# Two transformer layers on one core: VectorE's sums of squares of the next group's second tile are issued one slot earlier

**Trace summary.** The page is one execution under the profiler, slowest core; times in us unless marked ns, Lnnn a source line. Parts: engine busy times, 40 slices in busy tenths (PEclk is TensorE's granted clock), DMA queues, the critical chain, the costliest instruction groups (busy, mean ns, idle before and its releaser), DMA issues.

```text
span 2126.6 us, 36552 instructions
## 1 busy us (share of the span) xinstructions
PE 1874.5 (88%) x12941; PEld 1401.4 (66%) x12941; DVE 1513.1 (71%) x3745; ACT 1185.5 (56%) x2726; POOL 992.4 (47%) x781
## 2 busy tenths in 40 slices
PE   5569999999994899999999999988999999999997
PEld 4444444444433687777877878777787777877776
DVE  2677888777776676867768668686776867768674
ACT  0544545534352657566566665765656566575662
POOL 0324454656482544435444344543644545455461
PEclk7668999999997899999999999999999999999998
DMA  4100000101212000000000001111101000010000
GB/s 135 37 28 28 1 20 16 43 26 33 92 61 91 7 16 25 19 17 21 19 22 16 16 21 40 52 52 29 34 16 31 29 25 26 18 31 27 27 19 23
DMA packets 84023, 68.58 MB, mean 32 GB/s; under 512 B 10957, under 2 KB 79869, under 8 KB 83841
## 3 DMA queue, kind: packets, MB, share of 16 engines
q1 hardware_dynamic: 83841, 66.25, 10.0%
HBM read 45.22 MB, written 16.81 MB: 29 GB/s over the span
## 4 chain that ended last, share of the span: by engine, by line
PE 48%; DVE 28%; ACT 9%; issue 9%; POOL 2%; DMA 1%; SPq 0%; DVEq 0%; ACTq 0%; POOLq 0%
ACT share_x L1437 4%; PE bank_A L260 4%; PE bank_A L262 3%; PE bank_A L261 3%; PE ps_O L584 3%; PE bank_P L260 3%; PE ps_S L557 3%; DVE share_x L1623 3%; PE bank_A L1275 3%; PE bank_O L1298 2%; PE bank_P L262 2%; PE bank_P L261 2%; DVE share_k_lo L1688 2%; PE bank_T L1286 2%; DVE mxr L797 2%
## 5 line engine op out<-in xcount | busy, mean ns | idle before, releaser
L1845 POOL TENSOR_TENSOR share_x<-share_x,l_rinv 128x512 f32<-128x512 f32 (+1 forms) x256 | 250.8, 1001 | 339.1 <-DVE l_rinv L1631 339.0
L1833 POOL TENSOR_TENSOR l_t<-share_qk,share_v 128x512 f32<-128x512 f32 x128 | 179.0, 1420 | 378.7 <-DVE l_ss L1590 376.0
L1437 ACT ACTIVATE share_x<-share_x,l_nb 128x256 f32<-128x256 f32 (+1 forms) x512 | 248.1, 487 | 79.7 <-DVE l_nb L1623 79.4
L260 PE MATMUL bank_A<-share_q_hi,l_w_hi 128*114 128x256 f32 (+1 forms) x768 | 220.5, 287 | 3.1 <-DVE share_q_lo L1668 1.4
L262 PE MATMUL bank_A<-share_q_hi,l_w_lo 128*114 128x256 f32 (+1 forms) x768 | 216.0, 281 | 0.0
L261 PE MATMUL bank_A<-share_q_lo,l_w_hi 128*114 128x256 f32 (+1 forms) x768 | 215.9, 281 | 0.0
L1623 DVE CUSTOM_DVE_ANT_0 share_x<-bank_A,share_scr 128x256 f32<-128x256 f32 (+1 forms) x512 | 177.2, 400 | 37.4 <-PE bank_A L1275 37.0
L666 ACT ACTIVATE pr<-ps_S 128x1024 f32<-128x1024 f32 x128 | 130.8, 1024 | 126.2 <-PE ps_S L560 125.3
L1286 PE MATMUL bank_T<-ident,share_x 128*128 128x128 f32 x960 | 152.3, 290 | 47.2 <-POOL share_x L1845 35.4
L797 DVE TENSOR_REDUCE mxr<-ps_M 128x2 f32<-128x1024 f32 x128 | 154.8, 1210 | 39.3 <-PE ps_M L571 38.5
L946 POOL TENSOR_TENSOR acc<-acc,pr 128x1024 f32<-128x1024 f32 x64 | 157.6, 2462 | 48.0 <-ACT pr L666 43.6
(11 more groups left out here) (271 smaller groups left out, 5116.7 us busy)
## 6 DMA issues: line engine op xcount, KB each, us to landing
share_v<-x_layers SPq DMA_DIRECT2D x64, 128.0 KB, 2.4
share_x<-in_x SPq DMA_DIRECT2D x8, 512.0 KB, 3.8
base_rows<-share_x SPq DMA_DIRECT2D x16, 256.0 KB, 2.1
x_layers<-share_x SPq DMA_DIRECT2D x16, 256.0 KB, 2.1
share_v<-x_layers SPq DMA_DIRECT2D x64, 64.0 KB, 2.1
x_layers<-l_yb SPq DMA_DIRECT2D x32, 128.0 KB, 1.8
share_m<-base_rows SPq DMA_DIRECT2D x32, 128.0 KB, 2.6
out<-l_yb SPq DMA_DIRECT2D x32, 128.0 KB, 1.7
```

The source lines that it names most:

```text
L260: pe.matmul(out, a_hi, b_hi, start=(start and k == 0), stop=False)
L1437: eng.activation(row, row, ACT.Exp, bias=nb[:, R % SS, e:e + 1], scale=-1.0, accum_out=rsum[:, R % SS, e:e + 1]).then_inc(ex_ready, 1)
L1833: eng.tensor_tensor(dst[:, :, :, lo:lo + H2], src[:, :, :, hi:hi + H2], table[:, :, 1, lo:lo + H2].unsqueeze(2).to_broadcast([P, 2, LH, H2 ...
L1845: eng.tensor_tensor(row, row, rinv[:, R % SS, :].unsqueeze(2).to_broadcast([P, 2, P * windows(n)]), ALU.mult).then_inc(pn_ready, 1)
```

**Starting point.**

| | before |
|---|---|
| median of 3 runs (lowest, highest) | 2131.66 us (2125.36, 2134.8) |
| the profiled execution's own time | 2128.36 us |
| its span | 2126.6 us |
| granted TensorE clock, mean | 0.948 |
| TensorE matmuls busy | 1874.5 us (88%) |
| VectorE busy | 1513.1 us (71%) |
| ScalarE busy | 1185.5 us (56%) |
| GpSimd busy | 992.4 us (47%) |
| chain that ended last | PE 48%, DVE 28%, ACT 9%, issue 9%, POOL 2%, DMA 1% |

**Computes.**

```python
def _layer(x, wqkv, qs, ksc, wo, lg, lb, w1, b1, w2, b2):
    h = shift_token(x)              # second half of the features comes from the token before
    q, k, v = split(h @ wqkv)
    q = l2norm(q) * qs              # per head: needs the sum of squares of 64 elements
    k = l2norm(k) * ksc
    q, k = rotary_xpos(q, k)
    o = local_attention(q, k, v)    # window of 128 tokens and the one before
    x = x + o @ wo
    h = shift_token(x)
    mu = h.mean(-1, keepdims=True)
    var = h.var(-1, keepdims=True)
    h = (h - mu) / jnp.sqrt(var + 1e-05) * lg + lb
    a, g = jnp.split(h @ w1 + b1, 2, axis=-1)
    x = x + (a * gelu(g)) @ w2 + b2
    return x
```

**Patch.** In groups 0 to 14 the sums of squares of the next group's second unit are issued by VectorE in slot 5, ahead of the moments of the group's third tile. Before, they were the last of VectorE's instructions in slot 6, behind `up_out`, `u_split` and the residual of the fourth tile. Only the start-up pass (g = -1) keeps them in slot 6. The number of instructions, their shapes and the other engines' programs are as they were.

```diff
                     if g >= 0:
                         if k == 5:
+                            if ahead:
+                                sums(following + 1)
                             moments(first + 2)
                         if k == 6:
                             residual(first + 3)
...
-                    if k in (3, 6, 11, 13) and ahead:
+                    if (k in (3, 11, 13) or k == 6 and g < 0) and ahead:
                         sums(following + k // 3 - 1)
```

**Outcome.** Run time went down by 1.1%.

The changed kernel takes 2105.9 us (median of 4 runs, 2104.5 to 2111.0) against 2130.0 us before (4 runs, one more than in the table above): a ratio of 0.9891, 95% interval 0.9862 to 0.992, so 24 us less, faster by 1.1%. The span of its profiled execution is 2105.0 us, 21.6 us shorter.

The account below looks back on a forecast made before the run. The prediction took TensorE to set the pace, with a 0.99 us gap to win in each of 15 groups, 15 us. It summed 2131.7 - 14 = 2118 us, with 2108 to 2131 us in 8 cases of 10.

Parts of the forecast that it names:

- the reduction would go into VectorE's idle time: VectorE, slot 5: the 1.21 us reduction moves into a 2.14 us DMA wait, putting off the third tile's moments by 0.7 us.
- GpSimd's rotation would start some 3 us sooner: GpSimd's rotation starts at 1285.5 instead of 1288.59 us, over by 1290.7, so the 2.22 us split takes a fraction.
- an earlier split would be held up instead: VectorE: an earlier split, off the critical chain, is held up by GpSimd instead; no size given.
- The moments of the fourth tile "up to 1.6 us sooner": VectorE, behind the split at 1291.75: the fourth tile's moments come up to 1.6 us sooner.
- TensorE can win only its own gap: TensorE in slot 9 waits 0.99 us for the second layer norm; the gain is that gap per group, 15 us altogether.
- 15 groups: The 0.99 us gap of TensorE was taken to be won in each of the 15 groups.
- The total: Whole kernel: 2131.7 - 14 = 2118 us; faster by over 0.5% given a chance of 0.62.
- The way to the slower side: Displaced rotation delays the split before the fourth tile's residual and the shift's DMA: 0.5 us more gap per group, 2139 us; slower 0.06.

**Why the prediction was right in its mechanism and wrong in its size.**

The main cause of the measured outcome: VectorE's second-layer-norm chain is no longer held up by GpSimd's rotation. GpSimd may start the rotation of the next group's second unit as soon as the moved reduction is done, and the change lets it start 3.0 us sooner. Before the change the subtraction that splits the third hidden tile (both inputs in SBUF) took 2.22 us because GpSimd's cosine multiplication of 2.40 us ran beside it; after it the same subtraction, at the same place in the group, takes 0.41 us, the moments of the fourth tile start 1.70 us sooner, and TensorE loses its standstill in slots 9 and 10, 13.1 us in the eight groups of the first layer or 1.64 us in each. Moving the reduction's own 1.21 us of VectorE work is worth nothing by itself, as two comparisons show. When GpSimd's rotation was held back to its old time in the changed kernel, it took 2126.9 us against 2128.1 us of the kernel before, no difference beyond the noise; when the rotation was cut to some tenths of a microsecond, the kernels with the old and with the new place of the reduction took 2098.7 and 2099.1 us.

Point by point, with times in a group counted from the start of its first pair of transposes:

- That the reduction would go into VectorE's idle time and delay the third tile's moments by 0.7 us without cost: right. It starts behind ScalarE's squares, and the moments start 0.62 us later in the group (+10.60 instead of +9.98 us).
- That GpSimd's rotation would start some 3 us sooner and leave the split of slot 8 free: right, +10.83 instead of +13.83 us, and 0.41 instead of 2.22 us.
- That an earlier split would be held up instead, off the chain: right, the split of slot 7 takes 2.26 us instead of 1.41 us, and VectorE's next instruction of the feed-forward chain (`up_out` of slot 8, the product of a hidden tile with its gate) starts at the same time in the group as before (+16.58 and +16.59 us).
- The moments of the fourth tile "up to 1.6 us sooner": right but for 0.1 us, 1.70 us.
- "TensorE can win only its own gap: 0.99 us in each of the 15 groups": this step failed. The term, TensorE's standstill in each group, was mis-sized: 0.99 us in the sum, 1.64 us measured on average over the first layer's eight groups. One group of the first layer shows where it comes from, if TensorE is counted from start to start instead of by its listed idle time. The second pair of transposes begins 1.16 us sooner in the group: it started 1.28 us behind the matmul before it and now 0.12 us, as unbroken matmuls of this size do, while the idle column counts from that matmul's modelled end. Behind the standstill the first matmuls follow each other more slowly, which is 0.07 us. And there is a second, smaller standstill that has no idle entry of its own: the first matmul of slot 10 starts at 1300.12 us, 0.53 us behind the last of slot 9, where unbroken ones keep 0.24 us. In the program it waits for the split of the transposed tile, which ends at 1299.22 + 0.76 = 1299.98 us. ScalarE's copy ahead of that split sits in its queue behind a copy that waits for VectorE's `up_out`, which VectorE runs only after the late layer norm. When the norm comes sooner, all of this goes: 0.29 us, 0.07 us in the first matmul behind it and another 0.07 us in the rest of slot 10. Together 1.16 + 0.07 + 0.29 + 0.14 = 1.66 us in this group.
- "15 groups": in 14. In the first group of the second layer TensorE waits for the norm 4.50 us before and 4.71 us after the change, a wait that the forecast counted as one of 0.99 us. There GpSimd's rotation stands behind other work of GpSimd, starts at +17.37 us in both kernels and holds up the norm's own small instructions (one took 2.33 us instead of 0.18 us).
- The total: 14 us forecast (the sum took off 14 where its own term gives 15, without a reason), 24 us measured. At 1.64 us in each of 14 groups the change would give 23 us, but that this comes so near to 24 is in part luck. The two profiled executions differ by 21.6 us: 13.1 us in the first layer, 5.9 us in the seven groups of the second, and 2.7 us ahead of the layers' first group and behind the start of their last, where the change alters nothing. In the second layer six groups gave between 0.4 and 1.8 us each and its first lost 1.5 us. The granted clock differs there: the group that gave 0.4 us ran at 0.96 against 0.98 before, the one that gave 1.8 us at 1.00 against 0.96. How much of the spread is the clock stays open.
- The way to the slower side, a residual delayed behind a held split and a DMA that comes late, did not occur, but a run shows it. With the reduction put behind the third tile's moments, 1.17 us later, the residual came 1.38 us later in the group than before the change, the fourth moments waited 1.01 us for the DMA, and the kernel took 2121.5 us against 2128.1 us, some 6.5 us of gain. There it ate gain and did not turn it round.

The two engines' behaviour is what the Trainium skill states on the page "SBUF — State Buffer", section "Who interferes with whom": a VectorE instruction with two SBUF inputs contends with a GpSimd instruction that reads SBUF, by an exclusive lock and not by sharing. This case's traces agree: the split ends 0.28 us after the multiplication that ran beside it (1291.75 + 2.22 against 1291.29 + 2.40), and `up_out`, with one input in PSUM, takes 0.48 us beside the same multiplication, as in the groups' other slots. That it is a port that is locked no run here shows.

**What to carry to other kernels.**

When an instruction of one engine takes five times its usual time, look at what ran beside it on the other, and ask which earlier signal sets the start of that work: moving the signal can be worth more than moving work. The sum of held-up time did not rank these kernels: busy time of the splits was 174.3 us before, 165.3 after, and 163.5 us in the kernel with the rotation held back, which was as slow as before. What matters is which of them has the critical chain, or a DMA, behind it. And size a standstill of TensorE by start-to-start times over everything that resumes late behind it, not by the idle entry of its first matmul.

**What the runs showed of the hardware that was not expected.**

The length of the hold goes by when the two instructions meet. The hold is recorded as busy time of the VectorE instruction, with no idle entry and no releaser beside it. A split of 0.41 us took 0.60, 0.74, 0.80, 1.42, 2.22, 2.26 or 2.44 us, according to how much of GpSimd's multiplication (1.3 us each for the sine halves, 2.4 us for the cosine) was left when it came up. Nor are only large instructions with two inputs in SBUF held: in the first group of the second layer a TENSOR_SCALAR with one SBUF input of 34 columns took 2.33 us instead of 0.18, and ended 0.05 us behind the cosine multiplication beside it. GpSimd pays little in return: where a split came between two of its multiplications, the next was recorded with some 0.2 us more, as in the kernel with the sums behind the moments:

```profile
1279.63 1.49 POOL L1835 TENSOR_TENSOR l_t<-share_qk,share_v 128x512 f32<-128x512 f32 x1
1281.06 2.60 POOL L1840 TENSOR_TENSOR l_t<-share_qk,share_v 128x1024 f32<-128x1024 f32 x1
```
